# Context key and value projections of a four-layer attention kernel as three fp16 products

**Profiler page.** The page is one execution under the profiler, slowest core; times in us unless marked ns, Lnnn a source line. Parts: engine busy times, 40 slices in busy tenths (PEclk is TensorE's granted clock), DMA queues, the critical chain, the costliest instruction groups (busy, mean ns, idle before and its releaser), DMA issues.

```text
span 6505.6 us, 154557 instructions
## 1 busy us (share of the span) xinstructions
PE 5952.5 (91%) x58376; PEld 3685.3 (57%) x58376; DVE 4855.0 (75%) x9782; ACT 4164.3 (64%) x9234; POOL 2747.3 (42%) x2358
## 2 busy tenths in 40 slices
PE   6999989989899998998989999899897999989988
PEld 4566456754466645774456664577444665457744
DVE  6887777757788777775778877777578887877756
ACT  4556686657656668665755566766575566676656
POOL 3466126740256512674025651277302655127730
PEclk9999999989999999998999999999899999999989
DMA  3111011110111101111011110111001111011100
GB/s 88 37 34 27 22 37 31 33 28 13 51 35 33 30 21 37 33 30 28 17 47 37 34 27 20 39 32 33 24 19 50 30 32 30 18 41 31 28 20 12
DMA packets 347787, 206.23 MB, mean 32 GB/s; under 512 B 165005, under 2 KB 319981, under 8 KB 346926
## 3 DMA queue, kind: packets, MB, share of 16 engines
q1 hardware_dynamic: 347054, 196.34, 11.9%
HBM read 105.18 MB, written 1.05 MB: 16 GB/s over the span
## 4 chain that ended last, share of the span: by engine, by line
PE 63%; DVE 14%; ACT 12%; issue 6%; POOL 4%; SPq 1%; DVEq 0%; DMA 0%; ACTq 0%; POOLq 0%
PE ring L1354 32%; PE scores L1354 15%; PE o_acc L1354 15%; ACT qop L1652 5%; DVE max_part L2113 3%; POOL weight_sum L1316 2%; ACT region L1652 2%; DVE o_inv L2136 2%; ACT probs L1798 2%; DVE region L2075 2%; DVE ring L2089 1%; DVE ring L2092 1%; ACT qm L1652 1%; DVE raw L2087 1%; DVE qop L2072 1%
## 5 line engine op out<-in xcount | busy, mean ns | idle before, releaser
L2113 DVE TENSOR_REDUCE max_part<-ring 128x1 f32<-128x400 f32 (+2 forms) x4608 | 2425.0, 579 | 513.0 <-PE ring L1354 478.8
L1798 ACT ACTIVATE probs<-scores 128x512 f32<-128x512 f32 (+1 forms) x3840 | 2087.9, 599 | 954.2 <-PE scores L1354 929.5
L1316 POOL TENSOR_TENSOR weight_sum<-weight_sum,probs 128x512 f32<-128x512 f32 (+1 forms) x1408 | 1786.9, 1269 | 193.9 <-ACT probs L1798 60.1
L1354 PE MATMUL o_acc<-probs,region 128*32 128x256 f32 (+2 forms) x13312 | 1327.4, 383 | 11.4 <-ACT probs L1798 5.0
L1652 ACT ACTIVATE region<-ring 64x400 f16<-64x400 f32 (+4 forms) x1744 | 817.0, 479 | 463.5 <-PE ring L1354 374.1
L1316 POOL TENSOR_TENSOR weight_sum<-probs 128x512 f32<-128x512 f32 x256 | 324.8, 1269 | 1540.9 <-PE ring L1354 1096.8
L1354 PEld LDWEIGHTS o_acc<-probs,region 128*32 128x32 f32 (+2 forms) x13312 | 637.6, 123 | 400.9 <-ACT probs L1798 139.4
L1354 PE MATMUL scores<-qop,region 128*64 128x256 f16 (+1 forms) x6400 | 811.4, 274 | 21.4 <-ACT qop L1652 14.5
L1354 PE MATMUL scores<-qop,x_cop 128*64 128x256 f16 (+1 forms) x6400 | 805.2, 272 | 0.0
L1354 PE MATMUL ring<-nk,qm 128*128 128x400 f16 (+2 forms) x2560 | 709.0, 337 | 51.5 <-DVE max_part L2113 22.4
L1354 PE MATMUL scores<-qm,nk 128*128 128x512 f16 (+1 forms) x1920 | 656.0, 389 | 57.0 <-ACT probs L1798 31.4
(11 more groups left out here) (170 smaller groups left out, 7168.0 us busy)
## 6 DMA issues: line engine op xcount, KB each, us to landing
x_cop<-region SPq DMA_DIRECT2D x256, 200.1 KB, 3.1
stage<-in_wide SPq DMA_DIRECT2D x512, 64.0 KB, 1.9
nk<-region SPq DMA_DIRECT2D x192, 100.1 KB, 2.2
stage<-in_wide SPq DMA_DIRECT2D x128, 128.0 KB, 2.5
v_stage<-in_wide SPq DMA_DIRECT2D x256, 64.0 KB, 1.9
wo_stage<-in_wide SPq DMA_DIRECT2D x32, 512.0 KB, 3.9
cop_few<-kop_few SPq DMA_DIRECT2D x256, 32.0 KB, 1.9
ff_w<-in_ff_w SPq DMA_DIRECT2D x24, 256.0 KB, 3.3
```

The source lines that it names most:

```text
L1316: pool.tensor_tensor(total, before, probs[0:rows_, (un.chunk + k) % PROBS, :], ALU.add)\
L1354: return pe.matmul(out, lhs, rhs, start=start, stop=stop, skip_group_check=True)
L1798: act.activation(to, src, ACT.Exp, scale=t.scale).then_inc(exp_done.sem, 1)
L2113: dve.tensor_reduce(dst, src, AX.X, ALU.max).then_inc(*release(one))
```

**Timings so far.**

| what | value |
|---|---|
| time, median of 3 runs | 6510.97 us (6509.54 to 6523.69) |
| profiled execution: own time, span | 6507.4 us, 6505.6 us |
| mean granted TensorE clock | 0.968 |
| busy: TensorE (PE) | 5952.5 us, 91% |
| busy: weight loads (PEld) | 3685.3 us, 57% |
| busy: VectorE (DVE) | 4855.0 us, 75% |
| busy: ScalarE (ACT) | 4164.3 us, 64% |
| busy: GpSimd (POOL) | 2747.3 us, 42% |
| chain that ended last | PE 63%, DVE 14%, ACT 12%, issue 6%, POOL 4%, SPq 1% |

**Computes.**

```python
# layer 0, cross-attention (wide, rotary): the context is normalized first
k, v = jnp.split(ctx @ wkv, 2, axis=-1)      # 96 -> 1024 and 1024
k = _rope(_heads(k), sk, ck)
# layer 2, cross-attention (wide)
k = (ctx @ Wk).reshape(b, j, heads, -1)      # 96 -> 1024
v = (ctx @ Wv).reshape(b, j, heads, -1)
# layers 1 and 3, cross-attention (narrow): 96 -> 128 -> keys and values of 128
y = text_embed @ W_ctx + b_ctx
k, v = _heads(y @ W_k), _heads(y @ W_v)
# all
sim = jnp.einsum('bhid,bhjd->bhij', q, k) * scale
o = jnp.einsum('bhij,bhjd->bhid', softmax(sim), v)
```

**Patch.**

- The context (`ctx_t`) and its normalized, scaled copy (`src_t`) are kept as two fp16 tiles, a high part (ScalarE writes it) and a low part (VectorE subtracts the high part from the PSUM value).
- The wide cross key and value weights are loaded once at the start, multiplied by 32, split into a high part (ScalarE) and a low part (VectorE) in 16 steps, and stored to DRAM; the units load the halves from there. The factor 32 is taken out again by the scores' scale and, for values, by the copy out of PSUM.
- The folded narrow weights (`fold_w`) are split in the same way.
- Each projection of the context is the sum of three fp16 products in PSUM: high by high, high by low, low by high.
- The planner gets durations for the new steps, and other durations for the projections, so the orders on the engines change too.

```diff
+            def in_halves(out, lhs, rhs, product):
+
+                product(out, lhs[0], rhs[0], True, False)
+                product(out, lhs[0], rhs[1], False, False)
+                return product(out, lhs[1], rhs[0], False, True)
...
                     elif kind == "keys":
-                        last = mm(out[:, 0:w], narrow_w[0:d, NARROW_AT[s], W_NK, :], keys_from(ATT[s], u)[:, k:k + w], True, True)
+                        if t.cross:
+                            last = in_halves(out[:, 0:w], [fold_w[:, t.src, 0, l, :] for l in range(2)],
+                                             [ctx_t[:, u % 2, l, k:k + w] for l in range(2)], mm)
...
                     elif kind == "op":
                         a0, w = t.kc[i - 1]
-                        last = mm_64(out[:, 0:w], stage[0:t.dk, w_at, k, W_K:W_K + P], src[0:t.dk, a0:a0 + w], True, True)
+                        if t.cross:
+                            halves = k_split_of(un)
+                            last = in_halves(out[:, 0:w], [halves[:, k, l, :] for l in range(2)],
+                                             [src[:, l, a0:a0 + w] for l in range(2)], mm_64)
+                        else:
+                            last = mm_64(out[:, 0:w], stage[:, w_at, k, W_K:W_K + P], src[:, a0:a0 + w], True, True)
...
                     elif kind == "val":
-                            last = mm_64(out[0:r, m * P:(m + 1) * P], src[0:t.dk, (t0 + m) * P:(t0 + m) * P + r],
-                                      v_stage[0:t.dk, w_at, :], True, True)
+                            if t.cross:
+                                halves = v_split_of(un)
+                                last = in_halves(out[0:r, m * P:(m + 1) * P], [src[:, l, at:at + r] for l in range(2)],
+                                                 [halves[:, l, :] for l in range(2)], mm_64)
...
 ScalarE, the context's high parts
+                        if j == 0 and u == 0:
+                            act.wait_ge(kv_stored, 16 * len(SPLITS))
                         if j < 4:
-                            last = copy(ctx_t[:, u % 2, a0:a0 + w], out[0:DC, 0:w])
+                            copy(ctx_t[:, u % 2, 0, a0:a0 + w], out[0:DC, 0:w]).then_inc(ctx_high.sem, 1)
                         else:
-                            last = copy(src_t[0:DC, u % 2, a0:a0 + w], out[0:DC, 0:w], scale=cols[0:DC, C_CLNW:C_CLNW + 1],
-                                        bias=cols[0:DC, C_CLNB:C_CLNB + 1])
+                            copy(out[0:DC, 0:w], out[0:DC, 0:w], scale=cols[0:DC, C_CLNW:C_CLNW + 1],
+                                 bias=cols[0:DC, C_CLNB:C_CLNB + 1]).then_inc(ctx_high.sem, 1)
+                            act.wait_ge(ctx_high.sem, ctx_high.at((s, u), 2 * j - 3))
+                            copy(src_t[:, u % 2, 0, a0:a0 + w], out[0:DC, 0:w]).then_inc(ctx_high.sem, 1)
...
 VectorE, the low parts
+                def context_low(one, j):
+                    dve.wait_ge(ctx_high.sem, ctx_high.at((s, u), j + 1 if j < 4 else 2 * j - 2))
+                    dve.tensor_tensor(to[:, 1, :], ring[0:DC, bank(one), 0:w], to[:, 0, :], ALU.subtract).then_inc(*release(one))
...
+                def split_low_weights(i):
+                    dve.wait_ge(kv_high, i + 1)
+                    dve.scalar_tensor_tensor(kv_out[s][:, g, :, 1, :], kv_in[s][:, g, :, :], GAIN, kv_out[s][:, g, :, 0, :],
+                                             ALU.mult, ALU.subtract).then_inc(kv_low, 1)
...
 the planner's durations
-            on("PE", 0.7 if kind == "keys" and t.cross else 0.45, *deps)
+            on("PE", 0.55 if kind == "keys" and t.cross else 0.45, *deps)
...
-            on("PE", 0.26 * nt, *deps)
+            on("PE", (0.18 if t.cross else 0.26) * nt, *deps)
...
-            self.part("PE", "op", due, one, 0.1 + w * 0.00155, deps, 0.2)
+            self.part("PE", "op", due, one, 0.06 + w * 0.00128 if t.cross and i else 0.1 + w * 0.00155, deps, 0.2)
...
-            self.part("PE", "val", due, one, 0.27 * nt, deps, 0.15)
+            self.part("PE", "val", due, one, (0.18 if t.cross else 0.27) * nt, deps, 0.15)
```

More of the change, by code:

```diff
@@ L45, in __init__ @@
         self.chunks = self.kt * self.halves
-        self.scale = float((64 if wide else 8) ** -0.5)
+        self.gain = GAIN if cross and wide else 1.0
+        self.scale = float((64 if wide else 8) ** -0.5) / self.gain
         self.dk = DC if (cross and wide) else D
@@ L196 @@
 CHUNKS = [(un, c) for un in UNITS for c in range(un.t.chunks)]
+SPLITS = [(s, g) for s in (1, 7) for g in range(H // 2)]
 AFTER = {"load": 1.5, "stats": 4.5, "ln": 1.2, "ctx": 1.0, "gate": 1.0, "fold": 1.2, "keys": 1.0, "val": 1.2, "turn": 1.2,
@@ L323, in place_jobs @@
                 put(at, "copy", n)
+    for i in range(len(SPLITS)):
+        put(2.0 + 6.0 * i, "split", i)
     clock, host = 0.0, free
@@ L365, in holds @@
         kind, sub, j = prelude(one[1])[one[3]]
-        on_act = kind in ("ctx", "fold", "val", "back") or kind == "ff" and (FFN[sub] < 2 or j % 2 == 0)
+        on_act = kind in ("val", "back") or kind == "fold" and j == 0 or kind == "ff" and (FFN[sub] < 2 or j % 2 == 0)
         return "ACT" if on_act else "DVE", one
@@ L398, in __init__ @@
                      "close": self.close, "scale": self.scale, "copy": self.copy, "expand": self.expand,
-                     "mask": self.mask}[one[0]]
+                     "mask": self.mask, "split": self.split}[one[0]]
             place((time, i), one)
@@ L446, in pre @@
             on("PE", 0.2 if j % 4 == 3 else 0.6, *deps)
-            on("ACT", 0.3 if j % 4 == 3 else 0.7, pe)
+            written = [("SP", ("split", len(SPLITS) - 1))] if j == 0 and u == 0 else []
+            on("ACT", (0.3 if j % 4 == 3 else 0.7) * (1 if j < 4 else 2), pe, *written)
+            on("DVE", 0.2 if j % 4 == 3 else 0.7, act)
             if j == 7:
@@ L524, in job, with weights @@
         (self.wide_job if t.wide else self.narrow_job)(due, one, un, t, n, j, kind, i, k, pe)
+    def weights(self, un):
+        if un.wide_at + 2 < len(self.wide) and self.wide[un.wide_at + 2].t.cross:
+            return [("SP", ("split", len(SPLITS) - 1))]
+        return []
     def inputs(self, un):
@@ L529, in inputs @@
         s, u = un.t.sub, un.u
[L530 removed]
+        return [("DVE", ("pre", s, u, len(prelude(s)) - 1))] + [("DVE", ("pre", s, u, m)) for m in of_kind(s, "ctx")]
     def wide_job(self, due, one, un, t, n, j, kind, i, k, pe):
@@ L548, in wide_job @@
             if j == t.last_op:
-                self.part("SP", "load", due, one, 2.1 if t.rope else 1.4, [pe], 2.5)
+                self.part("SP", "load", due, one, 2.1 if t.rope else 1.4, [pe, *self.weights(un)], 2.5)
         elif kind == "low":
@@ L572, in wide_job @@
             nt = t.vjobs[i][1]
-            self.part("PE", "val", due, one, 0.27 * nt, deps, 0.15)
+            self.part("PE", "val", due, one, (0.18 if t.cross else 0.27) * nt, deps, 0.15)
             self.part("ACT", "val", due, one, 0.6 if nt == 4 else 0.38 if nt == 2 else 0.28, [pe])
             if j == t.last_val:
-                self.part("SP", "v", due, one, 0.7, [pe], 2.5)
+                self.part("SP", "v", due, one, 0.7, [pe, *self.weights(un)], 2.5)
         else:
@@ L652, in copy, with split @@
         self.part("SP", "copy", due, one, 1.4, [("ACT", ("job", un.n, un.t.last_op))], 2.2)
+    def split(self, due, one):
+        self.part("ACT", "split", due, one, 0.4, [])
+        self.part("DVE", "split", due, one, 0.55, [("ACT", one)])
+        self.part("SP", "split", due, one, 0.6, [("DVE", one)], 4.0)
     def expand(self, due, one):
@@ L909, in build @@
         mod_w = region[:, 0:N_MOD * P].rearrange("p (m c) -> p m c", c=P)
+        kv_in = {1: region[0:DC, N_MOD * P:N_MOD * P + H // 2 * 3 * P].rearrange("p (g k c) -> p g k c", k=3, c=P),
+                 7: region[0:DC, 0:H // 2 * 2 * P].rearrange("p (g k c) -> p g k c", k=2, c=P)}
+        kv_out = {1: ctx_t[:, :, :, :].rearrange("p u l k -> p (u l k)")[:, 0:H * 3 * P]
+                  .rearrange("p (g k l c) -> p g k l c", k=3, l=2, c=P),
+                  7: src_t[:, :, :, :].rearrange("p u l k -> p (u l k)")[:, 0:H * 2 * P]
+                  .rearrange("p (g k l c) -> p g k l c", k=2, l=2, c=P)}
+        kv_split = {s: nc.dram_tensor(f"kv_split{s}", (H // 2, DC, k, 2, P), F16, kind="Internal").ap()
+                    for s, k in ((1, 3), (7, 2))}
         cond_silu = o_inv[:, 0, 0:B]
@@ L973, in build @@
         hn_rstd_ready = per_prelude("hn_rstd_ready", lambda s, u: 2 * (s == 9))
+        ctx_high = per_prelude("ctx_high", lambda s, u: 12 * (s == 1))
+        fold_high = per_prelude("fold_high", lambda s, u: int(u == 0 and s in NARROW and NARROW[s].cross))
+        kv_loaded = [sem("kv_loaded1"), sem("kv_loaded7")]
+        kv_high, kv_low, kv_stored = sem("kv_high"), sem("kv_low"), sem("kv_stored")
         const_in, narrow_in = sem("const_in"), sem("narrow_in")
@@ L1043, in values_of, with k_split_of, v_split_of @@
```

(54 more changed lines are left out.)

46 lines of the change are left out of this document (38 added, 8 removed).

**Effect.** The edit hardly moved the run time (-0.18%).

The changed kernel takes 6499.74 us (median of 17 runs) against 6512.42 us for the kernel before on the same chips. The ratio is 0.9982, 95% interval 0.9974 to 0.999: faster by 0.18%, about 12 us, where 185 us were forecast.

The account below looks back on a forecast made before the run. The prediction took TensorE to set the pace in both wide attentions over the context. It counted gains of 100 us in the first, 75 in the second and 10 in the narrow part, 185 in all: 6325 us, range 6250 to 6440.

Parts of the forecast that it names:

- the rotary stage: First wide cross-attention over the context: 100 us gained, out of about 134 us of TensorE work, VectorE blocking part.
- the plain one: Second wide cross-attention over the context: 75 us gained, out of 80 us of TensorE work.
- the narrow layers: Narrow keys and values, 64 pieces and some 200 tiles: about 20 us less TensorE work, 10 us counted as gain.
- That step: Two wide attentions over the context: TensorE, busy 244.92 and 245.66 of 250 us, sets the pace; about 235 us work lost.
- a key projection of 400 columns: Wide attentions' key projections: three fp16 products take 0.51 us instead of 0.675, saving 127 us on 768 projections.
- a value tile: Wide attentions' value projections: three fp16 pairs take about 0.163 us instead of 0.22, saving 87 us on 1536 full tiles.
- the prediction's split by stage: TensorE work saved in the wide attentions: about 134 us in the first, 80 us in the second.
- The splitting at the start: Weight splitting at program start: claimed to run beside the first self-attention; no time was counted for it.
- The other side: Value projections: 128-column fp16 tiles bound by weight loads, 0.33 us for 0.22, costing 169 us, near 6550 us; slower 0.06.

**Why 12 us came instead of 185.**

The prediction was 6325 us, 185 us below the kernel before; the side was right, but the 12 us are what is left of a gain and of losses nearly as large. The prediction priced the change by TensorE's busy time: of what TensorE loses, 100 us were to be gained in the rotary stage, 75 in the plain one and 10 in the narrow layers, and nothing was to be lost elsewhere. That step failed. What the runs show in its place, in the order of size: only part of TensorE's time became time (79 us in the two wide stages instead of 175), the order of the instructions got worse (67 to 79 us), and the start got later (29 us).

**The operations were sized right.** The prediction took 0.51 us for a key projection of 400 columns as three pairs of fp16 tiles, from 0.675 us, and about 0.163 us for a value tile, from 0.22. Measured were 0.515 and 0.168 us. One fp32 product takes four times the time of one fp16 pair (0.675 against 0.17 us), so three fp16 products take three quarters of it. The Trainium skill, FP8 and Floating Point Precision, section TensorE Precision Notes, says of true fp32 that it is four passes, with the halves multiplied each with each; the trace agrees in the time. A small slip is in the prediction's split by stage: 512 key projections at 0.165 us and 768 value tiles at 0.057 us make 128 us for the rotary stage, not 134, and the other half makes 86, not 80.

**The main cause: time taken off TensorE became time only in part.** The prediction reasoned from 98% busy in both wide stages that TensorE sets the pace, kept back 34 of 134 us for VectorE in the rotary stage, and 5 of 80 in the plain one. What this was worth without the worse order is seen in the changed kernel with the planner's old durations for these projections; it took 6440.02 us, ratio 0.988, 78 us below the kernel before. There no steady unit is at half clock. TensorE's busy time fell by 1.66 us a rotary unit (25.11 to 23.45) and the unit by 0.98 (25.45 to 24.47); in the plain stage by 1.16 us and 0.73. From the first to the last unit the rotary stage gave 43.3 us and the plain stage 36.0. VectorE's share of the time explains little of it in the plain stage, where it is busy 15.5 of 22 us:

```profile
1247.71:1269.71 22.00, 21.76 (x262) 15.94 (x260) 15.53 (x29) 15.48 (x33) 18.51 (x15) 1.00 0.12 30
```

The account that fits is a loop of handoffs: TensorE projects, VectorE turns and reduces, ScalarE copies, TensorE scores. While a handoff runs, TensorE is busy with other work, and what becomes shorter there gives nothing. In the chain of four rotary units before, TensorE's three lines are 71% while the engine is 98% busy:

```profile
by line: PE ring L1354 41.5%; PE scores L1354 15.0%; PE o_acc L1354 14.6%; ACT qop L1652 8.5%; DVE o_inv L2136 6.9%; DVE region L2075 4.6%; ACT region L1652 2.3%; DVE ring L2092 2.3%; issue 2.3%; DVE ring L2089 1.9%; DVEq L2091 0.2%; DVEq L
```

That could have been read before the change was built. Two kinds of run bear the account out from the other side: making VectorE's reciprocal of 1.76 us a copy of 0.42 us shortened the rotary unit by 0.6 us in both kernels, while TensorE was 98% busy before; and leaving out one product of three in the changed kernel shortened the unit by 0.72 us of 2.1 removed. No engine alone was the limit. Which handoff is reached when less is removed was not taken apart.

**The second cause: the order of the instructions got worse, which cost 67 to 79 us, and the prediction had no term for it.** The diff also gives the planner new durations, and the planner writes the order of every engine's queue; the prediction does not mention it. The two causes taken apart:

```
ratio to the kernel before     old durations in the planner   new durations
fp32 products                  1                              1.0121 (6587.17 us)
three fp16 products            0.988 (6440.02 us)             0.9982 (6499.74 us)
```

The products and what comes with them are worth 1.2% with the old durations, 78 us, and 1.4% with the new ones (0.9982/1.0121), 90 us. The new durations cost 1.0% with the new products (0.9982/0.988), 67 us, and 1.2% with the old, 79 us. With the value durations alone set back the changed kernel took 6505.3 us, so the loss hangs on the shorter key durations. In profiled executions of the changed kernel with new and with old durations it is 53 us: 29 in the rotary stage and 20 between the rotary and the plain cross-attention, where the narrow layer and a self-attention lie. That 20 us is all of the loss that the changed kernel shows there against the kernel before (20.6 us).

In the rotary stage the wait of TensorE for ScalarE's copies at the end of a unit is 0.17 us before, 0.71 us (mean) with fp32 products and the new durations, 0.71 us with the new products and the old durations, and 1.14 us with both new; VectorE's row maxima are 8.2% of the chain there, against 3.2% with the old durations. For the new products the new key duration was no error: 0.57 us is nearer to the measured 0.515 than the old 0.72. For the fp32 kernel it was one (0.675 measured), so that its order became worse is less of a surprise. Why exactly these sequences are worse stays open.

**The clock took part of it in the rotary stage.** In 11 of 36 steady units the granted clock was at its lower level, 1.2 GHz, just after the gap of 1.14 us, and those units took 26.30 us instead of 24.74: 17 of the 29 us. With the old durations, gap 0.71 us, none of 36 did. The gap alone does not decide it: with VectorE's reciprocal made a copy 1 of 36 did, and with the weight splitting moved to a later place in the queues 7 or 8, the gap in all three still 1.14 us. Over the program it is 542 us at the lower level against 413 before, summed from the clock's records. The Trainium skill, TensorE: Matmul & The Clock Gate, Part 1, gives the same two levels and ties the lower one to idleness; the trace agrees so far as the lower level starts behind the wait.

**The splitting at the start did not run beside the first self-attention.** The prediction gave it nothing. The first reciprocal came at 81.2 us instead of 65.8, and the first of the rotary stage 29.3 us late. ScalarE waited 21.59 us, to 54.15, for the load of weights that are needed in a later layer, and the first unit's copies stood behind in its queue. With the eight splitting steps of those weights moved behind the third unit's close, the first reciprocal came at 75.6 us, and with all sixteen splitting steps moved at 71.95. But at the first rotary reciprocal these two kernels were still 24.3 and 23.3 us late, so the place of the splitting explains 6 of the 29 us there. The first self-attention also carries the five added loads, which made SyncE's next loads 6.7 us late with all splitting moved, and the context's high and low parts; how the rest divides among them stays open. In total the two kernels had ratios of 0.9965 and 0.995 against 0.9982, and part of that gain is fewer half-clock units. The Trainium skill, TensorE: Matmul & The Clock Gate, section on the array's architecture, calls the queues of ScalarE and VectorE strictly first in, first out; the trace agrees.

**The other side did not occur.** The forecast's way to a slower kernel was that 128-column fp16 tiles would be bound by their weight loads at 0.055 us each. They start 0.028 us apart (24 in 0.67 us).

The ledger, in us, from profiled executions (their differences come out smaller than those of the medians, 61 for 78 and 8 for 12):

```
                                  forecast   changed kernel,   changed
                                             old durations     kernel
rotary cross-attention              -100         -43.3          -14.5
plain cross-attention                -75         -36.0          -43.7
narrow layers and all else           -10          -8.4          +20.9
start to first rotary reciprocal       0         +26.6          +29.3
sum                                 -185         -61            -8
```

One unit of sixteen of each wide stage lies, in each round, in the neighbouring rows. The step from the first column to the second is the incomplete transfer (96 us in the two wide stages) and the start (27 us); the step from the second to the third is the order (53 us), with the half-clock units in it.

**What to carry to other kernels.**

Where a planner orders the queues, a change of its durations is a change of its own: run the new operations in the old order and the old operations in the new order before the operations are judged. Do not price removed work by the engine's busy share: 98% busy and 71% of the chain of waits went with a gain of 0.6 us for each us removed. The share of the chain is nearer, but it is no price either. The reciprocal's 6.9% of the chain before is all of its 1.76 us in each unit, and of the 1.3 us taken off it less than half came back, as other waits took its place. New work at the start of a program delays what stands behind it in the queue, up to the arrival of its own data: here ScalarE's first copies stood behind a wait of 21.59 us.

**What the runs showed of the hardware.**

An fp32 matmul leaves two records in the trace but takes the time of four fp16 matmuls: 0.675 us against 0.17 us for a pair of 64-column tiles of 400 columns. Two fp16 tiles of 64 x 128 columns, each with weights of its own, took 0.056 us as a pair from start to start, against 0.054 us by width from the 0.17 us of 400 columns, so their weight loads cost nothing that shows. With one gap of 1.14 us in a rotary unit, in which TensorE was otherwise busy 23.2 of 24.7 us, 11 of 36 units ran in part at the lower clock and were 1.56 us longer; with a gap of 0.71 us none of 36 did. With the same gap and the same steady units, 7 and 8 of 36 did in the two kernels that split the weights later, so a count from one execution is not firm.
